# Two-layer vision tower on one core: the embedding stage with token products two duos ahead, split in halves

### Which function is being tuned?

```python
enc = einsum('bnd,dh->bnh', patches, W_proj) + b_proj        # 768 -> 192
h = concat([cls, enc], axis=1) + pos_embedding               # 37 tokens an image
xn = layernorm(h)
q, k, v = split(xn @ qkv_w.T)                                # 12 heads of 16
q_, k_ = relu(q) + SCALE, relu(k) + SCALE
kv = einsum('bnhe,bnhd->bhed', k_, v); k_sum = sum(k_, axis=1)
z = 1 / (einsum('bnhe,bhe->bnh', q_, k_sum) + EPS)
h = h + (einsum('bnhe,bhed->bnhd', q_, kv) * z) @ proj_w.T + proj_b
flat = layernorm(h)
scores = sqrt(softplus(flat @ gate_w))                       # 8 experts, top 2
# then: experts (silu), layer 1 attention, layer 1 routed FFN
```

### Which lines change?

Tokens of duo d+2 are made in step d, one tile of the duo after the keys-by-values and the other after the queries by sums. The tokens of duos 0 and 1 are made before the first step. VectorE multiplies the masked sums of d between adding the attention of d-1 and writing the gate rows of d-1, and takes up the tokens of d+2 behind the division of d. The gate logits are made later, behind the turning of duo d+1, from columns in a buffer of their own (in `kvm`), and land in the other set's bank 3. The turned attention goes to bank 1 in place of bank 0. The steps are written out in place of loops. The diff, cut:

```diff
         kvm = [p1.take(f"kvm{j}", [P, 4, V_COLS]) for j in range(2)]
+        gate_cols = [kvm[j].rearrange("p i n -> p (i n)")[:, 0:4 * P].rearrange("p (c n) -> p c n", c=2) for j in range(2)]
...
 # GpSimd
+            def embed_step(d, j):
+                if d > 0:
                     root0(d - 1, A0["ve"], A0["rs"], (ve2[1 - j], rs2[1 - j]))
-                if not last:
-                    if most:
-                        next_patches(d + 2)
-                    root0(d + 1, ve1, rs1, (ve[1 - j], rs[1 - j]))
+                if d + 3 < DUOS:
+                    next_patches(d + 3)
...
                     rows_to_dram(d - 1)
+                if d + 2 < DUOS:
+                    root0(d + 2, ve1, rs1, (ve[j], rs[j]))
+
+            next_patches(1)
             root0(0, ve1, rs1, (ve[0], rs[0]))
-            next_patches(1)
...
+            next_patches(2)
+            root0(1, ve1, rs1, (ve[1], rs[1]))
+            for d in range(DUOS):
+                embed_step(d, d % 2)
...
 # TensorE
+            def tokens(d, j, t):
+                pe.wait_ge(patches_in[t], 16 * d + 16)
+                for c in range(6):
+                    mm = pe.matmul(bank(j, 0)[:, t * D:(t + 1) * D], patches[t][:, c, :], w_tok[:, c, :], start=(c == 0), stop=(c == 5))
+                mm.then_inc(tok_mm, 1)
...
-                    mm = rows_by_weights(bank(j, 2)[:, 8 * t:8 * t + 8], xc, j, P, t, w_g, slice(0, 8))
+                    mm = rows_by_weights(bank(1 - j, 3)[:, 8 * t:8 * t + 8], gate_cols, j, P, t, w_g, slice(0, 8))
...
+            def embed_step(d, j):
-                if not last:
-                    tokens(d + 1, 1 - j)
                 keys_by_values(d, j)
+                if d + 2 < DUOS:
+                    pe.wait_ge(qset, d + 1)
+                    tokens(d + 2, j, 0)
+                if d > 0:
                     turned_duo(xn, 3, d - 1, 1 - j, A0["xn"], A0["xt_mm"])
-                    gate_logits(d - 1, 1 - j)
                 queries_by_sums(d, j)
+                if d + 2 < DUOS:
+                    tokens(d + 2, j, 1)
+                if d + 1 < DUOS:
+                    turned_duo(xn, 1, d + 1, 1 - j, xn1, xt1_mm)
+                if d > 0:
                     gate_logits(d - 1, 1 - j)
-                        pe.wait_ge(A0["lg"], d)
+                if d + 1 < DUOS:
                     keys_values(d + 1, 1 - j)
-                turned_duo(ao, 0, d, j, ao_set, at_mm)
+                turned_duo(ao, 1, d, j, ao_set, at_mm)
+                if d + 1 < DUOS:
                     queries(d + 1, 1 - j)
                 projection(d, j)
...
 # ScalarE
-                columns_duo(3, d - 1, 1 - j, A0["xt_mm"], A0["xt"], xc)
+                if d > 0:
+                    columns_duo(3, d - 1, 1 - j, A0["xt_mm"], A0["xt"], gate_cols)
...
 # VectorE
             def embed_step(d, j, last):
+                if d > 0:
+                    add_attention(d - 1, 1 - j)
+                masked_sums(d, j)
+                if d > 0:
+                    gate_rows(d - 1, 1 - j)
                 units(d, 0, 1)
+                if d > 0:
+                    rows_low(d - 1, 1 - j)
                 if not last:
-                    tokens(d + 1, 1 - j)
-                masked_sums(d, j)
-                rows_low(d - 1, 1 - j)
-                if not last:
-                    token_rows(d + 1, 1 - j, True)
-                logits(d - 1, 1 - j)
+                    token_rows(d + 1, 1 - j, d > 0)
                 over_keys(d, j)
+                if d + 2 < DUOS:
+                    tokens(d + 2, j)
+                if d > 0:
+                    logits(d - 1, 1 - j)
                 units(d, 1, 4 if last else 6)
```

More of the change, by code:

```diff
@@ L401, in rows_to_dram @@
                                    rows16[SLOT * im:SLOT * im + NTOK, bass.ds(2 * d, 2), :]).then_inc(rows_out, 16)
-            def embed_step(d, j, first, last, most):
-                if not first:
+            def embed_step(d, j):
+                if d > 0:
                     root0(d - 1, A0["ve"], A0["rs"], (ve2[1 - j], rs2[1 - j]))
-                if not last:
-                    if most:
-                        next_patches(d + 2)
-                    root0(d + 1, ve1, rs1, (ve[1 - j], rs[1 - j]))
-                if not first:
+                if d + 3 < DUOS:
+                    next_patches(d + 3)
+                if d > 0:
                     rows_to_dram(d - 1)
+                if d + 2 < DUOS:
+                    root0(d + 2, ve1, rs1, (ve[j], rs[j]))
+            next_patches(1)
             root0(0, ve1, rs1, (ve[0], rs[0]))
-            next_patches(1)
[L415 to L421, removed]
+            next_patches(2)
+            root0(1, ve1, rs1, (ve[1], rs[1]))
+            for d in range(DUOS):
+                embed_step(d, d % 2)
             root0(DUOS - 1, A0["ve"], A0["rs"], (ve2[1], rs2[1]))
@@ L568, in gate_logits @@
                 for t in range(2):
-                    mm = rows_by_weights(bank(j, 2)[:, 8 * t:8 * t + 8], xc, j, P, t, w_g, slice(0, 8))
+                    mm = rows_by_weights(bank(1 - j, 3)[:, 8 * t:8 * t + 8], gate_cols, j, P, t, w_g, slice(0, 8))
                 mm.then_inc(A0["lg_mm"], 1)
-            def embed_step(d, j, first, last):
-                if not last:
-                    tokens(d + 1, 1 - j)
+            def embed_step(d, j):
                 keys_by_values(d, j)
-                if not first:
+                if d + 2 < DUOS:
+                    pe.wait_ge(qset, d + 1)
+                    tokens(d + 2, j, 0)
+                if d > 0:
                     turned_duo(xn, 3, d - 1, 1 - j, A0["xn"], A0["xt_mm"])
-                    gate_logits(d - 1, 1 - j)
-                queries_by_sums(d, j)
-                if not last:
-                    turned_duo(xn, 1, d + 1, 1 - j, xn1, xt1_mm)
-                    if not first:
-                        pe.wait_ge(A0["lg"], d)
+                queries_by_sums(d, j)
+                if d + 2 < DUOS:
[3 more added lines that the diff above has]
+                if d > 0:
+                    gate_logits(d - 1, 1 - j)
+                if d + 1 < DUOS:
                     keys_values(d + 1, 1 - j)
-                turned_duo(ao, 0, d, j, ao_set, at_mm)
-                if not last:
+                turned_duo(ao, 1, d, j, ao_set, at_mm)
+                if d + 1 < DUOS:
                     queries(d + 1, 1 - j)
@@ L592, in _ @@
             pe.matmul(bank(1, 0)[:, 0:D], onehot, addrows, start=True, stop=True).then_inc(posb_mm, 1)
-            tokens(0, 0)
+            for t in range(2):
+                tokens(0, 0, t)
             pe.wait_ge(posb_set, 1)
+            for t in range(2):
+                tokens(1, 1, t)
             turned_duo(xn, 1, 0, 0, xn1, xt1_mm)
@@ L899, in embed_step @@
                 units(d, 0, 1)
-                rows_high(d - 1, 1 - j)
+                if d > 0:
+                    rows_high(d - 1, 1 - j)
                 units(d, 1, 2)
-                columns_duo(3, d - 1, 1 - j, A0["xt_mm"], A0["xt"], xc)
+                if d > 0:
+                    columns_duo(3, d - 1, 1 - j, A0["xt_mm"], A0["xt"], gate_cols)
                 units(d, 2, 3)
@@ L908, in embed_step @@
                     values17(d + 1, 1 - j)
-                columns_duo(0, d, j, at_mm, at_set, xc)
+                columns_duo(1, d, j, at_mm, at_set, xc)
                 if last:
@@ L915, in _ @@
             values17(0, 0)
[L916 to L925, removed]
+            for d in range(DUOS):
+                embed_step(d, d % 2, d == DUOS - 1)
             act.wait_ge(zeroed, 16 * (ZERO_STORES + 1))
             rows_high(DUOS - 1, 1)
-            columns_duo(3, DUOS - 1, 1, A0["xt_mm"], A0["xt"], xc)
+            columns_duo(3, DUOS - 1, 1, A0["xt_mm"], A0["xt"], gate_cols)
             def turned(k, par):
@@ L1174, in logits @@
                 dve.wait_ge(A0["lg_mm"], d + 1)
-                dve.tensor_copy(glog[:, bass.ds(2 * d, 2), :], bank(j, 2)[:, 0:16].rearrange("p (t e) -> p t e", t=2)).then_inc(A0["lg"], 1)
+                dve.tensor_copy(glog[:, bass.ds(2 * d, 2), :], bank(1 - j, 3)[:, 0:16].rearrange("p (t e) -> p t e", t=2)).then_inc(A0["lg"], 1)
             def embed_step(d, j, last):
-                add_attention(d - 1, 1 - j)
-                gate_rows(d - 1, 1 - j)
+                if d > 0:
[3 more added lines that the diff above has]
+                    gate_rows(d - 1, 1 - j)
                 units(d, 0, 1)
+                if d > 0:
+                    rows_low(d - 1, 1 - j)
                 if not last:
-                    tokens(d + 1, 1 - j)
-                masked_sums(d, j)
-                rows_low(d - 1, 1 - j)
-                if not last:
-                    token_rows(d + 1, 1 - j, True)
-                logits(d - 1, 1 - j)
+                    token_rows(d + 1, 1 - j, d > 0)
                 over_keys(d, j)
+                if d + 2 < DUOS:
+                    tokens(d + 2, j)
+                if d > 0:
```

(4 more changed lines are left out.)

### What does the profiler show before the change?

The page is one execution under the profiler, slowest core; times in us unless marked ns, Lnnn a source line. Parts: engine busy times, 40 slices in busy tenths (PEclk is TensorE's granted clock), DMA queues, the critical chain, the costliest instruction groups (busy, mean ns, idle before and its releaser), DMA issues.

```text
span 742.8 us, 17602 instructions
## 1 busy us (share of the span) xinstructions
PE 638.7 (86%) x6352; PEld 569.1 (77%) x6353; DVE 444.1 (60%) x1134; ACT 298.9 (40%) x580; POOL 142.6 (19%) x169
## 2 busy tenths in 40 slices
PE   4889999975989699999999906899979999999986
PEld 3788888874989578778778805698868888888885
DVE  1466766765886245545445427778875766666752
ACT  0242423343465234344344302556433464454442
POOL 2022222222177210000000047233200000000000
PEclk9887877875899899999999966999997999999999
DMA  7355656452044240011101071011100000000000
GB/s 259 123 177 165 203 165 197 129 161 72 21 154 152 61 83 26 26 32 32 32 22 30 23 227 21 18 31 40 23 1 1 7 2 7 7 8 7 7 7 7
DMA packets 35332, 51.40 MB, mean 69 GB/s; under 512 B 9129, under 2 KB 25309, under 8 KB 35035
## 3 DMA queue, kind: packets, MB, share of 16 engines
q1 hardware_dynamic: 27002, 36.33, 15.4%
q0 software_dynamic: 8288, 14.48, 7.5%
HBM read 39.39 MB, written 11.33 MB: 68 GB/s over the span
## 4 chain that ended last, share of the span: by engine, by line
PE 58%; DVE 13%; issue 10%; POOL 7%; ACT 4%; DMA 4%; DVEq 3%; SPq 0%; POOLq 0%; ACTq 0%
PE banks L630 16%; PE banks L639 5%; POOL moe_rows_in L432 4%; PE banks L519 4%; PE banks L508 3%; PE banks L520 3%; PE banks L714 2%; PE banks L515 2%; PE banks L715 2%; PE banks L749 2%; PE banks L703 2%; PE banks L704 2%; DVE xn L1094 2%; PE banks L818 2%; PE banks L738 2%
## 5 line engine op out<-in xcount | busy, mean ns | idle before, releaser
L630 PE MATMUL banks<-xt,w 128*128 128x128 f16 x2160 | 153.4, 222 | 0.1
L630 PEld LDWEIGHTS banks<-xt,w 128*128 (+1 forms) x2160 | 135.7, 98 | 13.7 <-issue 0.7
L1257 DVE TENSOR_SCALAR upc<-banks 128x384 f32<-128x384 f32 x72 | 40.1, 557 | 98.7 <-PE banks L630 98.6
L883 ACT COPY xc<-banks 128x512 f32<-128x512 f32 x56 | 32.8, 586 | 141.0 <-PE banks L508 141.0
L455 POOL DMA_INDIRECT got<-moe_rows_out,gather_at x32 | 31.1, 973 | 174.8 <-DMA moe_rows_out<-ysb 166.1
L639 PE MATMUL banks<-w2r,eh 128*128 (+1 forms) x648 | 59.9, 246 | 1.2 <-DVE eh L1263 0.9
L941 ACT ACTIVATE sil<-banks 128x384 f32<-128x384 f32 x72 | 34.9, 491 | 64.7 <-PE banks L630 62.9
L944 ACT CAST eh<-h 128x384 f16<-128x384 f32 x72 | 36.6, 508 | 54.2 <-DVE h L1260 54.2
L461 POOL TENSOR_TENSOR rs<-ve,neghalf 128x2 f32<-128x2 f32 x24 | 18.7, 777 | 199.3 <-DVE ve L1090 199.3
L639 PEld LDWEIGHTS banks<-w2r,eh 128*128 128x128 f16 x648 | 48.0, 97 | 9.1 <-issue 2.3
L508 PE MATMUL banks<-ident,xn 128*128 128x128 f32 x128 | 23.9, 316 | 30.7 <-DVE xn L1094 30.7
(11 more groups left out here) (221 smaller groups left out, 1344.3 us busy)
## 6 DMA issues: line engine op xcount, KB each, us to landing
stage<-moe_dram SPq DMA_DIRECT2D x28, 384.0 KB, 6.0
patches<-x_patches_dram POOLq DMA_DIRECT2D x16, 384.0 KB, 4.6
w<-moe_dram SPq DMA_DIRECT2D x16, 288.0 KB, 6.6
xg<-moe_rows_in SPq DMA_DIRECT2D x36, 96.0 KB, 1.9
moe_rows_out<-ysb SPq DMA_DIRECT2D x36, 96.0 KB
w<-moe_dram SPq DMA_DIRECT2D x8, 384.0 KB, 6.6
moe_rows_in<-rows SPq DMA_DIRECT2D x4, 672.0 KB, 8.4
w_f<-ffn_w_dram SPq DMA_DIRECT2D x1, 1536.0 KB, 9.7
```

The costliest lines, as they stand in the source:

```text
L630: mm = pe.matmul(o, w, xt16[par][:, x, :], start=(i == 0), stop=(i == 4))
L1257: dve.tensor_scalar(upc[g], banks[:, 3 + g, 0:3 * P], LIMIT * XSCALE * WSCALE, -LIMIT * XSCALE * WSCALE, ALU.min, ALU.max).then_inc(M["cli ...
```

### How long did it take before?

| what | value |
|---|---|
| median of 3 runs | 745.72 us (742.67 to 746.84) |
| profiled execution, time / span | 744.72 us / 742.8 us |
| TensorE busy | 638.7 us (86%) |
| VectorE busy | 444.1 us (60%) |
| ScalarE busy | 298.9 us (40%) |
| GpSimd busy | 142.6 us (19%) |
| granted TensorE clock, mean of the span | 0.913 |
| DMA | 51.40 MB, mean 69 GB/s |

### What was expected?

TensorE was taken to bound the eight embedding steps, with VectorE close. A step falls 3.5 us to 15.5 us; six steps gain 21 us, the start zero: 745.7 - 21 = 725 us, range 715 to 738.

### Faster or slower?

Faster: a run takes 3.5% less time than it did.

The changed kernel takes 718.49 us (median of 4 runs, 715.37 to 723.74) against 745.9 us (median of 4): ratio 0.9649, 95% interval 0.9602 to 0.9696. The profiled execution took 716.08 us, its span is 714.0 us. Inside that span TensorE is busy 620.5 us (638.7 before) with the same 6352 products, and the mean granted clock is 0.941 (0.913 before).

A forecast was written before the change was run, and what follows sets the result against it.

The forecast's parts named there:

- What bounds the stage: Embedding steps: TensorE sets the pace; its products need about 14.8 us a step at full clock, against 17.46 us busy.
- The clock is slow behind both waits: Embedding step before: behind TensorE's waits of 0.67 and 0.77 us for ScalarE's copies, it runs 5.9 us at clock 0.50.
- The token halves fill TensorE's waits: Embedding step: token halves go where TensorE waited, gate logits cover the keys-and-values copy; a gate-row wait of 0.7 us remains.
- The step of 15.5 us: Embedding stage: a step falls from 19.06 us to 15.5 us, 3.5 us less, if the clock mostly stays up.
- Six steps gain, first and last count zero: Embedding stage: the six steps between first and last have the full gain, 21 us; the start counts zero.
- The start costs nothing: Stage start: duo 1's tokens wait for patches, but first keys-by-values stay near 29.34 us; counted as zero.
- Slower by weight loads that don't keep up: Embedding steps: at 158 GB/s the step stays 19 us, patches cost some 6 us, kernel 752 us; any slowdown over 0.5%: 0.07.
- A clock that still falls in each step, 737 us: Embedding steps: the clock still falls once in each step, giving a kernel of about 737 us; no chance given.

### Why was the prediction right?

The forecast was 725 us (715 to 738), faster; 718.49 us were measured.

The main cause is TensorE's clock. In the kernel before, TensorE waited 0.67 us and 0.77 us for ScalarE's copies in each step (one of the eight duos), and ran part of the step at a granted clock of 0.50, the level of 1.2 GHz. With the waits covered, the products of a step take 14.40 us at 1.00 (2.4 GHz) in place of 17.43 us at 0.82: 3.03 us of the 4.19 us by which a step became shorter (19.06 to 14.87). This is shown from the other side too: the kernel before with products that nothing reads put into those two waits, and nothing else changed, took 727.44 us against 745.38, and its step fell from 19.06 to 16.14 us at a clock of 1.00, with more work in it. The other 1.16 us are waits of TensorE that are gone.

The Trainium skill, page "TensorE: Matmul & The Clock Gate", section "A second HAM failure mode: psum-queue depth-cycling", tells of a kernel in which frequent short pauses between groups of products make the clock go down and up again, at a cost paid anew between them. The trace agrees: pauses of under 1 us, and in each of the six steps between the first and the last the clock goes down to 0.50 and up again (6.8 us at 0.50 in the step of 19.06 us).

Point by point:

- *What bounds the stage.* The forecast said that TensorE does, that a slow stretch of 5.9 us costs about 2.6 us and that the products need about 14.8 us at the full clock. Measured: 14.40 us. Right, but the whole slow stretch was 6.8 us long, with 6.03 us busy, so the saving was 3.03 us.
- *The clock is slow behind both waits*, said the forecast. In the step that it read, the clock falls behind the first wait, the one ahead of the gate logits, and 0.2 us before the second begins. That filling both waits keeps it up is shown; which of them matters is not.
- *The token halves fill TensorE's waits*, and the gate logits cover the copy for keys and values. The halves are not needed for it. With both halves in one piece behind the keys-by-values, the kernel took 718.97 us and no wait for a copy came back in the middle steps. With the gate logits put back ahead of the second half, waits of 0.21 us and 0.68 us came back. It is the later place of the gate logits that covers both copies.
- *The step of 15.5 us* was the term that was mis-sized: 14.87 us were measured. The products took 0.4 us less than the estimate, and the wait for the gate rows, estimated at 0.7 us, took 0.47.
- *Six steps gain, first and last count zero.* The six gave 26.12 us (21 forecast). The first add of the attention came 1.91 us earlier and the last step became 2.12 us shorter, which the forecast left out; of these 30.15 us the end of the kernel keeps 28.8 in the profiled executions, and the medians differ by 27.4. Behind the last gather of the experts' rows the same work took 220.1 us in the profiled execution after and 217.6 us before, at a clock 0.02 lower over most of it (0.95 and 0.97); why was not tried.
- *The start costs nothing.* It held: TensorE waits 3.82 us for patches ahead of duo 1's tokens, and the first keys-by-values stand at 28.85 us (29.34 before).
- *Slower by weight loads that don't keep up.* It did not come: in the shorter steps the transfers ran at 213 and 250 GB/s where the forecast's bad case held them at 158, and TensorE waited for no patches in the middle steps. The 158 GB/s was no limit in the kernel before either, where the step from 82.45 us ran at 209.
- *A clock that still falls in each step, 737 us.* It did not come for the middle steps, which ran at 1.00. The clock falls in the two last ones, which make no tokens (0.88 and 0.62; the last one had 0.62 before as well).

What each part carries, in runs with one part put back or taken alone:

- The loops written out alone, in the kernel before: nothing that could be told for sure (743.29 us, ratio 0.9971, 0.9942 to 1.0).
- The tokens in one piece: no difference that could be told (718.97 us).
- The gate logits ahead of the tokens' second half: 726.65 us, from a middle step of 16.04 us and a last step but one of 17.84 us.
- VectorE's masked sums put back behind the gate rows and the first weight unit: 731.34 us, with a wait of 1.28 us ahead of the queries by sums.

With the gate logits put back the clock stayed at 1.00 in all five steps that make tokens, and with the masked sums put back it fell in one of the five; so neither of them holds it by itself. Being two duos ahead was not undone alone, and stays untested as a part.

### What carries over to other kernels?

Where a chain of dependent products alternates with short waits, read the granted clock of the stretch behind the waits before you price the waits: here, beside 1.44 us of waits for copies, the products of a step took 3.03 us more because part of them ran at half the clock. A cheap test for such a loss is to fill the waits with products that nothing reads; what the time falls by is about what a better order can win by the clock (here 2.92 us a step). Behind that, look for the next engine: after the change VectorE is busy 13.50 of 14.87 us and TensorE idle for 0.47, so further work on TensorE's order alone has little left to take.

### What did the runs show of the hardware?

The same wait does not always have the same price. With VectorE's masked sums put back to their late place in the changed kernel, two steps that follow each other each have a wait of 1.28 us ahead of the queries by sums; behind the first the half of the tokens took 3.90 us and the step 17.80 us at a mean clock of 0.90, behind the second 2.22 us and 16.12 us at 1.00. And with the gate logits put back ahead of the tokens' second half, 1.34 us of idle time in a step of 16.04 us left the clock at 1.00, while 1.63 us in the step of 19.06 us of before went with 0.82. Nor does the clock have to fall behind the last wait before the slow products: in the step of 19.06 us it fell at 91.2 us, 0.2 us before the wait of 0.77 us began. So whether an open wait costs the clock too has to be read from the trace of that very kernel.
